# A routed mixture of experts on one core: slots filled by gathers from token order in place of scatters from the routing stage

## The chip, the cores and the metric

The kernel runs on one NeuronCore of a Trainium2 chip. The metric is the device time of one execution in microseconds (us), median of the runs. One further execution was profiled; it gives the rows below. Engines: PE (TensorE), DVE (VectorE), ACT (ScalarE), POOL (GpSimd), SP (SyncE); DMAs are issued from SP, ACT and POOL.

## The reference

Two batches of 1024 tokens, 512 features, fp32. An adaptive layer norm and an attention block with a memory term are added to x. Then, with a second modulated layer norm h:

```
logits = h @ gate_w                      # 8 experts
top_logits, top_idx = top_k(logits, 2); top_w = softmax(top_logits)
cw = zeros(T, 8).at[token, top_idx].add(top_w)
for e in range(8):
    out += cw[:, e:e+1] * ((silu(h @ w0[e]) * (h @ w1[e])) @ wo[e])     # 512 -> 1024 -> 512
x = x + gb * out
```

## The kernel before, in words

There are three blocks, each ended by all five engines together: `project_and_attend`, `route`, `experts`.

**Attention** (to 860 us) leaves x in SBUF. Beside it SP clears the DRAM arrays `slots_x` and `slots_y` (3 tiles at a time, L360 `clear_slots`), and expert 0's weights are split into a high and a low part and stored as `first_parts`.

**Routing** (L1165 to L1441). SP loads expert 0's parts (10 MB, L1198) and stores x to the output (4 MB, L1199). DVE finishes the layer-norm statistics of 16 token tiles (L1221 to L1226) and normalises each tile in two passes (L1236, L1247) into a ring of four buffers `h_tok`. PE transposes a tile (L1393), multiplies the gate matrix with it (L1403, gate stationary, result 8 x 128) and, for two tiles at a time, turns the result to 128 x 8 (L1412); ACT moves each result from PSUM (L1354, L1365) and keeps h in `m.q` (L1359). DVE then picks the two best experts of every token (L1267 to L1282) and adds the two one-hot vectors as `chosen`. PE ranks them: one product with a triangular matrix (L1435) and 16 with a matrix of ones (L1438) give, for every token and expert, how many tokens come before it. DVE (L1295 to L1332) makes of the counts the first tile of each expert, and of rank and start a slot number for each of a token's two choices. A slot tile is 128 slots of one expert; there are 39. POOL then writes each token row of `m.q` to its two slots in `slots_x`: 32 indirect DMAs of 128 rows (L1210), and waits for all.

**Experts** (L1476 to L1787). A loop over 39 slot tiles, two to a turn, no instruction of which depends on the routing except the choice of weights: `tile_expert[r]` (L1608) selects the weight buffer and which count of `weights_ready` must have come. ACT loads tile r+2 (`load_rows`, L1682) when it has copied tile r+1's transpose. PE order in step r: transpose of hidden(r-1), products with W0 and W1 for tile r (`widen`, L1621, 48 products), transpose of tile r+1 (`turn_rows`, L1603), products with Wo for tile r-1 (`narrow`, L1644, 24 products). POOL is the engine that splits each expert's weights into two parts: the second half of Wo (`cut_rest`, L1542 and L1544, buffer `rest_parts`), W0 and W1 (L1470, L1472; then `weights_ready`), and the first half of Wo (then `half_ready`). It works one expert ahead, in its own order: `cut_rest(0)`, then for e = 1 to 7 W0, W1, first half of Wo, `cut_rest(e)`. Weights lie in two buffers; buffer 1 takes up words 2 CUT to 4 CUT, its high part words 3 CUT to 4 CUT, with CUT = 10240 words a partition. SP loads the raw weights of expert e+1 once the last tile of expert e-1 has been narrowed (L1522). At the end POOL gathers the two result rows of each token and the sum is added to the output.

## Time and the profile before

| | us |
|---|---|
| runs | 1695.47, 1698.05, 1698.60 (median 1698.05) |
| the profiled execution, its own time | 1699.58 |
| its span, first to last instruction | 1697.8 |
| attention block | 0 to 860.5 |
| routing block | 860.5 to about 965 |
| experts, first transpose to last instruction | 967.8 to 1697.8 |
| PE busy | 1551.3 (91%) |

The span is cut into 40 slices in the page's second part; a digit is the busy share in tenths. All starts below are us from the span's start. A row with a lone number after the start time is a busy time; a bracket gives the idle time of that engine just before and who ended it.

### The profile page before, as it was taken

How to read it: one execution, taken by the hardware profiler on the slowest of the kernel's cores; microseconds unless marked ns; L12 is line 12 of the kernel's file. 1: busy time of each engine (PE TensorE's matmuls, PEld its weight loads, DVE VectorE, ACT ScalarE, POOL GpSimd, SP SyncE). 2: the span in 40 equal slices, each digit the busy share in tenths (PEclk: the TensorE clock that was granted, in tenths of full speed). 3: DMA queues.
4: the chain of work that ended last, by engine and by line, in shares of the span. 5: the costliest groups of instructions: out<-in, count | busy, mean ns of one | idle time of the engine just before them, and what ended most of it. 6: DMA issues, size and time to landing. Idle time of an engine off the chain costs nothing. (4 is left out here: it accounts for less than half of the span.)

```text
span 1697.8 us, 28551 instructions
## 1 busy us (share of the span) xinstructions
PE 1551.3 (91%) x10448; PEld 954.9 (56%) x10449; DVE 887.5 (52%) x1015; ACT 832.8 (49%) x1595; POOL 580.8 (34%) x387
## 2 busy tenths in 40 slices
PE   6888999999999999999964199999999999999994
PEld 2664333333333333333343188888888888888883
DVE  4545998999999999999553021111211112111115
ACT  3653788888888888888941012112112112112120
POOL 0355011252222222211102580538270808072855
PEclk8999999999999999999986599999999999999997
DMA  6354464445544555462273530404232314041436
GB/s 231 125 129 93 63 138 99 76 100 100 100 100 100 100 101 100 101 162 77 77 280 129 209 119 31 173 31 179 99 105 69 135 34 176 30 180 62 130 106 124
DMA packets 75087, 194.09 MB, mean 114 GB/s; under 512 B 10808, under 2 KB 13160, under 8 KB 73204
## 3 DMA queue, kind: packets, MB, share of 16 engines
q1 hardware_dynamic: 56340, 151.42, 33.2%
q0 software_dynamic: 7424, 20.98, 4.5%
q10 hardware_dynamic: 11232, 20.45, 3.6%
q8 instruction: 60, 0.98, 0.3%
q14 instruction: 31, 0.25, 0.1%
HBM read 123.29 MB, written 68.44 MB: 113 GB/s over the span
## 5 line engine op out<-in xcount | busy, mean ns | idle before, releaser
L820 DVE TENSOR_REDUCE arena<-psum 128x1 f32<-128x1024 f32 x512 | 625.0, 1221 | 67.9 <-PE psum L994 62.6
L701 ACT ACTIVATE arena<-psum 128x512 f32<-128x512 f32 x1024 | 555.9, 597 | 92.0 <-PE psum L1081 70.0
L1621 PE MATMUL psum<-w_parts,xT_parts 128*128 x1872 | 448.2, 395 | 2.9 <-DVE xT_parts L1745 1.7
L1621 PEld LDWEIGHTS psum<-w_parts,xT_parts 128*128 128x128 f32 x1872 | 346.8, 189 | 74.0 <-issue 3.5
L1097 PE MATMUL psum<-arena 128*32 128x256 f32 x4096 | 327.2, 391 | 9.0 <-ACT arena L673 8.5
L1081 PE MATMUL psum<-stack_q,stack_k 50*128 50x512 f32 x1024 | 266.0, 498 | 0.3 <-ACT arena L687 0.2
L994 PE MATMUL psum<-stack_k,stack_q 48*128 48x512 f32 x1024 | 214.4, 401 | 10.2 <-DVE arena L820 8.0
L1081 PEld LDWEIGHTS psum<-stack_q,stack_k 50*128 50x128 f32 x1024 | 103.3, 183 | 213.8 <-ACT arena L701 193.3
L1757 DVE TENSOR_TENSOR hidden<-hidden,psum 128x512 f32<-128x512 f32 x78 | 53.6, 687 | 295.7 <-PE psum L1621 295.7
L1751 DVE TENSOR_TENSOR hiddenT_parts<-psum,hiddenT_parts 128x512 fp32r<-128x512 f32 x78 | 53.8, 691 | 257.4 <-ACT hiddenT_parts L1702 257.4
L1097 PEld LDWEIGHTS psum<-arena 128*32 128x32 f32 x4096 | 82.0, 108 | 183.0 <-issue 122.2
L1472 POOL TENSOR_TENSOR w_parts<-w_raw,w_parts 128x4096 fp32r<-128x4096 f32 (+1 forms) x21 | 158.7, 7557 | 3.0
L1542 POOL CAST rest_parts<-rest_raw 128x2048 fp32r<-128x2048 f32 x8 | 15.2, 1895 | 332.6 <-DMA rest_raw<-in_wo 332.6
L449 POOL TENSOR_TENSOR shift_low<-arena,shift_high 16x128 fp32r<-16x128 f32 x32 | 14.2, 443 | 325.6 <-ACT arena L623 325.6
L1644 PE MATMUL psum<-w_parts,hiddenT_parts 128*128 x468 | 117.2, 399 | 7.9 <-issue 6.1
L1708 ACT COPY y_rows<-psum 128x512 f32<-128x512 f32 x39 | 22.8, 586 | 205.6 <-PE psum L1644 205.6
L1696 ACT ACTIVATE hidden<-psum 128x512 f32<-128x512 f32 x78 | 46.7, 598 | 140.2 <-PE psum L1621 140.2
L1644 PE MATMUL psum<-rest_parts,hiddenT_parts 128*128 128x512 f32 x468 | 112.5, 389 | 0.0
L994 PEld LDWEIGHTS psum<-stack_k,stack_q 48*128 48x128 f32 x1024 | 101.0, 187 | 20.2 <-DVE arena L820 12.5
L1702 ACT CAST hiddenT_parts<-psum 128x512 fp32r<-128x512 f32 x78 | 45.7, 587 | 125.4 <-PE psum L1631 97.8
L1688 ACT CAST xT_parts<-psum 128x512 fp32r<-128x512 f32 x39 | 22.9, 587 | 159.9 <-PE psum L1603 159.9
L1644 PEld LDWEIGHTS psum<-w_parts,hiddenT_parts 128*128 128x128 f32 x468 | 85.2, 188 | 26.4 <-issue 9.8
(182 smaller groups left out, 1339.2 us busy)
## 6 DMA issues: line engine op xcount, KB each, us to landing
w_raw<-in_w SPq DMA_DIRECT2D x14, 2048.0 KB, 9.7
stack_q<-q_parts SPq DMA_DIRECT2D x96, 256.0 KB
w_parts<-first_parts SPq DMA_DIRECT2D x2, 5120.0 KB, 22.9
slots_x<-arena SPq DMA_DIRECT2D x13, 768.0 KB, 3.8
slots_y<-arena SPq DMA_DIRECT2D x13, 768.0 KB, 6.8
x_rows<-slots_x ACTq DMA_DIRECT2D x39, 256.0 KB, 2.6
slots_y<-y_rows ACTq DMA_DIRECT2D x39, 256.0 KB, 2.1
rest_raw<-in_wo SPq DMA_DIRECT2D x8, 1024.0 KB, 6.2
```

The costliest lines, as they stand in the source:

```text
L701: nc.scalar.activation(probs[s % 2][:, half, h, :], unit_bank(unit), ACT.Exp, scale=DH ** -0.5).then_inc(unit_free, 1)
L820: nc.vector.tensor_reduce(peaks[:, g % 2, column:column + 1], slots[slot_of(p)].rearrange("p b n -> p (b n)"), AX, ALU.max, negate=True).t ...
L994: last = nc.tensor.matmul(slots[slot_of(p)][:, half, :], stack_q[g % BUFFERS][rows, c, head, s:s + P], stack_k[g % BUFFERS][rows, :], star ...
L1081: nc.tensor.matmul(unit_bank(unit + half), stack_k[u][rows, t * P:(t + 1) * P], stack_q[u][rows, c, h, :], start=True, stop=True).then_inc ...
L1097: last = nc.tensor.matmul(ps_out[32 * head:32 * head + 32, columns], values[g % 2][:, 4 * half + t, :], probs[s % 2][:, half, head, column ...
L1472: nc.gpsimd.tensor_tensor(low, raw, high, ALU.subtract)
L1621: last = nc.tensor.matmul(ps, xT[:, u, x_part, k, :], parts[:, buffer, at:at + CHUNK], start=k + p == 0, stop=k == KD - 1 and p == 2)
L1644: last = nc.tensor.matmul(ps_y, hiddenT_parts[c][:, h_part, k, :], w, start=c + k + p == 0, stop=c == 1 and k == 3 and p == 2)
L1696: nc.scalar.activation(hidden[:, c], ps_gate[c], ACT.Silu).then_inc(silu_ready, 1)
L1702: nc.scalar.copy(hiddenT_parts[c][:, HIGH], ps_hT[c].rearrange("p (k s) -> p k s", k=4)).then_inc(hT_ready, 1)
L1751: nc.vector.tensor_tensor(hiddenT_parts[c][:, LOW], ps_hT[c].rearrange("p (k s) -> p k s", k=4), hiddenT_parts[c][:, HIGH], ALU.subtract). ...
L1757: nc.vector.tensor_tensor(hidden[:, c], hidden[:, c], ps_up[c], ALU.mult).then_inc(hidden_ready, 1)
```

## The change

Part by part:

- `clear_slots`: only `slots_y` is cleared, 13 DMAs in groups 0 to 12 of attention; `slots_x` no more (before 26 DMAs).
- Normalising: the statistics of tiles 0 to 7 are used before those of tiles 8 to 15 are measured; both passes write to `m.q`, tile by tile, with no ring; ACT's copy to `m.q` is gone; ACT stores `m.q` to a new DRAM array `h_rows` in four DMAs of 1 MB.
- Logits: the transposed tile is the stationary operand, the gate the moving one, so the result is 128 x 8 at once; L1365, L1412 and the small copies of L1256 go, two copies remain. The loops on PE, ACT and DVE are unrolled.
- Idle products of 384 columns on PE, into an unused bank: six at the start, seven between the logits and the ranking.
- Ranking: one product with ones for the sums of the tiles, one with the triangular matrix; the prefix sum over 16 tiles is four adds on DVE.
- The token of each slot: DVE makes one-hot matrices of slot tile and slot row, PE multiplies them (32 products of bf16, 78 columns), and `token_of` holds the token of every slot; a slot without one gets token 0.
- POOL gathers tiles 0 and 1 from `h_rows` into `x_rows` in the routing block (no scatter). In the experts block it gathers the other 37 tiles in six groups (2, 4, 7, 7, 8, 9 tiles) into a ring of 20 tiles which lies at word 3 CUT, and copies each group to `slots_x` by one DMA from its own queue (`keep_group`). `cut_rest(0)` stands behind the first two groups, the cutting of expert 1 behind all six and their landing. ACT waits for a tile's group before it loads the tile.
- `choice`, `share`, `starts`, `tile_expert` are made after `slots_ready`.
- The constants are 129 columns wider.

```diff
-                    clear_slots(dram.slots_x, g)
-                else:
-                    for n in range(g - SLOT_TILES // 3, SLOT_TILES // 3, GROUPS - SLOT_TILES // 3):
-                        clear_slots(dram.slots_y, n)
+                    clear_slots(dram.slots_y, g)
...
-            pool.wait_ge(h_kept, TILES)
+            pool.wait_ge(h_stored, 16 * TILES // 4)
             pool.wait_ge(m.slots_ready, 1)
-            for i in range(TILES):
-                for j in range(2):
-                    nc.gpsimd.indirect_dma_start(
-                        out=dram.slots_x,
-                        out_offset=bass.IndirectOffsetOnAxis(ap=m.slots[:, j, i:i + 1], axis=0),
-                        in_=m.q[:, i, :], in_offset=None).then_inc(scattered, 16)
-            pool.wait_ge(scattered, 16 * 2 * TILES)
+            pool.wait_ge(x1_kept, 16)
+            for r in range(2):
+                gather_tile(nc, m, dram, r, m.x_rows[:, r, :]).then_inc(m.first_rows[r], 16)
...
+            first, second = slice(0, TPB), slice(TPB, TILES)
+            statistics(first)
+            measure(TPB, TPB + 4)
+            invert(0, first)
+            normalise(0, 4)
+            measure(TPB + 4, TILES)
+            statistics(second)
+            normalise(4, TPB)
+            invert(1, second)
+            normalise(TPB, TILES)
+            for half in range(2):
+                keep_logits(half)
+            own.sync()
...
+                own.done(nc.vector.memset(sums[n][:, 0:PAD + 1, :], 0.0))
+            own.sync()
 
             dve.wait_ge(ranked, 1)
-            own.done(nc.vector.tensor_copy(counts, ps_rank[:, TILES, :]))
-            own.sync()
-            own.done(nc.vector.tensor_tensor(over, counts[:, :, None].to_broadcast([P, EXPERTS, 16]),
+            own.done(nc.vector.tensor_copy(sums[0][:, PAD + 1:PAD + 1 + TILES, :], ps_sums))
+            own.sync()
+            for n in range(4):
+                here, there = sums[n % 2], sums[1 - n % 2]
+                own.done(nc.vector.tensor_tensor(there[:, PAD:PAD + TILES + 1, :], here[:, PAD:PAD + TILES + 1, :],
+                                                 here[:, PAD - 2 ** n:PAD + TILES + 1 - 2 ** n, :], ALU.add))
+                own.sync()
+            total_rows = sums[0][:, PAD + TILES, :]
...
+            own.done(nc.vector.tensor_tensor(masked_picks, picks,
+                                             base[:, None].to_broadcast([P, 2, TILES, EXPERTS]), ALU.mult))
+            own.sync()
+            own.done(nc.vector.tensor_reduce(slot_pair, masked_picks, AX, ALU.add))
+            own.sync()
+            own.done(nc.vector.tensor_tensor(m.slots[:, 0, :], slot_pair[:, 0, :], slot_pair[:, 1, :], ALU.min))
+            own.done(nc.vector.tensor_tensor(m.slots[:, 1, :], slot_pair[:, 0, :], slot_pair[:, 1, :], ALU.max))
+            own.sync()
+            own.done(nc.vector.tensor_scalar(slot_tile, m.slots[:, :, :], 7, None, ALU.logical_shift_right))
+            own.done(nc.vector.tensor_scalar(slot_row, m.slots[:, :, :], P - 1, None, ALU.bitwise_and))
+            own.sync()
+            H = [P, 2, TILES, SLOT_TILES]
+            own.done(nc.vector.tensor_tensor(tile_hits, slot_tile[:, :, :, None].to_broadcast(H),
+                                             m.tile_ids[:, None, None, :].to_broadcast(H), ALU.is_equal))
+            own.sync()
+            own.done(nc.vector.tensor_scalar(token_parts[:, :, :, 1, :], tile_hits, m.row_number, None, ALU.mult))
+            own.done(nc.vector.tensor_tensor(token_parts[:, :, :, 0, :], tile_hits,
+                                             m.tile_ids[:, None, 0:TILES, None].to_broadcast(H), ALU.mult))
+            for j in range(2):
+                for half in range(2):
+                    tiles = slice(half * TPB, (half + 1) * TPB)
+                    own.done(nc.vector.tensor_tensor(
+                        row_hits[:, j, tiles, :], slot_row[:, j, tiles, None].to_broadcast([P, TPB, P]),
+                        m.columns[:, None, :].to_broadcast([P, TPB, P]), ALU.is_equal))
+                    own.sync()
+                    dve.sem_inc(hits_ready, 1)
+            dve.wait_ge(tokens_found, 1)
+            own.done(nc.vector.tensor_copy(token_low, ps_token[:, 1, :]))
+            own.sync()
+            nc.vector.scalar_tensor_tensor(m.token_of[:, :], ps_token[:, 0, :], float(P), token_low,
+                                           ALU.mult, ALU.add).then_inc(m.slots_ready, 1)
...
+            def store_h(n):
+
+                act.wait_ge(h_ready, 4 * n + 4)
+                act.dma_start(h_rows[:, 4 * n:4 * n + 4, :], m.q[:, 4 * n:4 * n + 4, :]).then_inc(h_stored, 16)
+
+            h_rows = dram.h_rows.rearrange("(i p) d -> p i d", p=P)
+            find_std(0, slice(0, TPB))
+            for i in range(4):
+                turned(i)
+            find_std(1, slice(TPB, TILES))
+            store_h(0)
+            for i in range(4, TILES):
+                turned(i)
+                if i % 4 == 3:
+                    store_h(i // 4)
...
+            def stay_busy(products):
+
+                for _ in range(products):
+                    nc.tensor.matmul(core.psum[:, 7, 0:3 * P], m.ident, m.consts[:, 0:3 * P], start=True, stop=True)
+
             pe.wait_ge(m.gate_loaded, 16)
-
-            def turn_tile(i, u):
+            stay_busy(6)
...
+                    last = nc.tensor.matmul(ps_logits[i // TPB][:, i % TPB, :], hT[i % 2][:, k, :], m.gate[:, k, :],
+                                            start=k == 0, stop=k == KD - 1)
...
+            stay_busy(7)
             pe.wait_ge(chosen_ready, 1)
-            nc.tensor.matmul(ps_rank[:, 0:TILES, :], m.before, chosen[:, 0:TILES, :], start=True, stop=False,
-                             skip_group_check=True)
-            for i in range(TILES):
-                last = nc.tensor.matmul(ps_rank[:, i + 1:TILES + 1, :], m.ones[:, :],
-                                        chosen[:, i:i + 1, :].to_broadcast([P, TILES - i, EXPERTS]),
-                                        start=False, stop=i == TILES - 1, skip_group_check=True)
+            nc.tensor.matmul(ps_sums, m.ones, chosen, start=True, stop=True)
+            last = nc.tensor.matmul(ps_rank, m.before, chosen, start=True, stop=True)
             last.then_inc(ranked, 1)
+
+            for j in range(2):
+                for i in range(TILES):
+                    if i % TPB == 0:
+                        pe.wait_ge(hits_ready, 2 * j + i // TPB + 1)
+                    last = nc.tensor.matmul(ps_token, row_hits[:, j, i, :], token_parts[:, j, i, :, :],
+                                            start=j + i == 0, stop=j == 1 and i == TILES - 1)
+            last.then_inc(tokens_found, 1)
...
+            def gather_group(g):
+
+                first, end = ROW_GROUPS[g]
+                if first >= 22:
+                    pool.wait_ge(row_kept[g - 3], 16)
+                    pool.wait_ge(row_kept[g - 2], 16)
+                for r in range(first, end):
+                    gather_tile(nc, m, dram, r, m.row_ring[:, (r - 2) % RING_TILES, :]).then_inc(row_gathered[g], 16)
+
+            def keep_group(g):
+
+                first, end = ROW_GROUPS[g]
+                at = (first - 2) % RING_TILES
+                pool.wait_ge(row_gathered[g], 16 * (end - first))
+                pool.dma_start(slots_x[first:end].rearrange("r p d -> p r d"),
+                               m.row_ring[:, at:at + end - first, :]).then_inc(row_kept[g], 16)
+
+            gather_group(0)
+            gather_group(1)
+            keep_group(0)
+            keep_group(1)
             pool.wait_ge(half_ready, 1)
             cut_rest(0)
+            gather_group(2)
+            gather_group(3)
+            keep_group(2)
+            keep_group(3)
+            gather_group(4)
+            gather_group(5)
+            keep_group(4)
+            keep_group(5)
+            for g in (3, 4, 5):
+                pool.wait_ge(row_kept[g], 16)
...
+                for g, (first, end) in enumerate(ROW_GROUPS):
+                    if isinstance(r, int) and first <= r < end:
+                        act.wait_ge(row_kept[g], 16)
...
+            for j in range(1, 3):
+                step(2 * j, 0, True)
+                step(2 * j + 1, 1, True)
+            for g in (2, 3, 4, 5):
+                act.wait_ge(row_kept[g], 16)
+            with act.Fori(3, PAIRS - 1) as j:
...
+ROW_GROUPS = ((2, 4), (4, 8), (8, 15), (15, 22), (22, 30), (30, SLOT_TILES))
+RING_TILES = 20
+
+
+def gather_tile(nc, m, dram, r, to):
+    return nc.gpsimd.indirect_dma_start(
+        out=to, out_offset=None, in_=dram.h_rows,
+        in_offset=bass.IndirectOffsetOnAxis(ap=m.token_of[:, r:r + 1], axis=0))
...
+        m.row_ring = core.place("row_ring", 3 * CUT, [RING_TILES, D])
```

## Rows read from the trace of the kernel before

**Rows 1.** Windows from routing on: length, then busy us (count) by engine, clock, DMA, GB/s

```profile
860.50:919.70 59.20, 39.57 (x258) 29.59 (x258) 38.25 (x97) 22.79 (x44) 0.00 (x0) 0.77 0.63 249
919.70:967.80 48.10, 0.00 (x0) 0.00 (x0) 0.47 (x4) 0.00 (x0) 31.02 (x32) 0.50 0.49 184
```

**Rows 2.** Timeline of the routing block's start: start, us, engine, line

```profile
860.59 4.84 DVE L1221 BATCH_NORM_STATS2 stats<-x_tokens 128x6 f32<-128x512 f32 x8 [2.84 <-PEq L273]
...
865.47 0.18 DVE L1154 TENSOR_TENSOR mean<-stats 128x16 f32<-128x16 f32 x1
...
867.12 1.41 DVE L1236 SCALAR_TENSOR_TENSOR arena<-x_tokens,mean,mod 128x512 f32<-128x512 f32 x2
...
869.34 1.08 PE L1393 MATMUL psum<-consts,arena 128*128 128x128 f32 x4 [12.50 <-DVE arena L1247]
```

**Rows 3.** Timeline of PE over two token tiles in the middle of the loop

```profile
881.49 0.66 PE L1393 MATMUL psum<-consts,arena 128*128 128x128 f32 x4
...
882.07 1.04 PE L1403 MATMUL psum<-arena,gate 128*8 128x128 f32 x8
...
885.22 0.65 PE L1393 MATMUL psum<-consts,arena 128*128 128x128 f32 x4
```

**Rows 4.** Timeline from the last logits to the first scatter

```profile
902.23 0.17 DVE L1256 COPY arena<-psum 128x16 f32<-128x16 f32 x1 [1.85 <-PE psum L1412]
...
906.44 0.80 PE L1435 MATMUL psum<-arena,consts 128*128 128x128 f32 x2 [4.24 <-DVE arena L1285]
...
907.03 6.83 PE L1438 MATMUL psum<-arena,consts 128*128 128x128 f32 x32
...
913.90 0.17 DVE L1295 COPY arena<-psum 128x8 f32<-128x8 f32 x1 [6.78 <-PE psum L1438]
...
919.74 1.25 POOL L1210 DMA_INDIRECT slots_x<-arena,slots  x1 [59.57 <-DVEq L1332]
```

**Rows 5.** Groups by line: DVE durations by size (count, busy us, mean ns)

```profile
L1325 DVE TENSOR_TENSOR arena<-arena 128x128 f32<-128x128 f32 x2 | 0.6, 292 | 0.1
...
L820 DVE TENSOR_REDUCE arena<-psum 128x1 f32<-128x1024 f32 x512 | 625.0, 1221 | 67.9 <-PE psum L994 62.6
```

**Rows 6.** Timeline of the last scatter, the first row loads and the first transpose

```profile
959.25 0.96 POOL L1210 DMA_INDIRECT slots_x<-arena,slots  x1 [0.30 <-issue]
965.14 0.88 ACTq L1682 DMA_DIRECT2D x_rows<-slots_x  x2
967.81 0.72 PEld L1603 LDWEIGHTS psum<-consts,x_rows 128*128 128x128 f32 x4 [54.04 <-DMA x_rows<-slots_x]
```

**Rows 7.** Timeline of POOL at the experts' start

```profile
973.46 1.89 POOL L1542 CAST rest_parts<-rest_raw 128x2048 fp32r<-128x2048 f32 x1 [13.25 <-DMA rest_raw<-in_wo]
...
980.27 3.61 POOL L1470 CAST w_parts<-w_raw 128x4096 fp32r<-128x4096 f32 x1 [0.17 <-issue]
...
1005.92 1.90 POOL L1470 CAST w_parts<-w_raw 128x2048 fp32r<-128x2048 f32 x1 [0.17 <-issue]
```

**Rows 8.** Timeline of PE: first products of tiles 0 and 5, and narrow(5)

```profile
970.61 12.70 PE L1621 MATMUL psum<-w_parts,xT_parts 128*128 x48 [1.69 <-DVE xT_parts L1745]
...
1056.44 5.72 PE L1621 MATMUL psum<-w_parts,xT_parts 128*128 x24
...
1087.33 2.99 PE L1644 MATMUL psum<-w_parts,hiddenT_parts 128*128 x12 [1.03 <-issue]
```

**Rows 9.** Timeline near the end: POOL's only direct DMAs, two of 128 rows

```profile
1666.07 1.94 POOL L1565 DMA_DIRECT2D out<-arena  x2 [0.65 <-issue]
```

**Rows 10.** DMA issues: KB each, median us from issue to landing

```profile
out<-x_tokens SPq DMA_DIRECT2D x1, 4096.0 KB, 39.5
...
w_raw<-in_w SPq DMA_DIRECT2D x1, 2048.0 KB, 7.7
...
slots_y<-y_rows ACTq DMA_DIRECT2D x39, 256.0 KB, 2.1
```

**Rows 11.** A window while a weight load of 2 MB was in flight (columns as in the first group)

```profile
974.00:976.00 2.00, 2.00 (x10) 1.60 (x9) 0.00 (x0) 0.60 (x1) 1.84 (x2) 1.00 1.02 406
```

More of the change, by code:

```diff
@@ L1258, in _, with measure @@
-            normalise(0, own)
-            with dve.Fori(1, TILES // RING) as j:
-                normalise(j, Chain(dve, dve_own, own.count + (j - 1) * RING))
-            own.count += RING * (TILES // RING - 1)
-            for n in range(TILES // 2 - 2, TILES // 2):
-                keep_logits(n, n % 2)
-            dve.wait_ge(logit_used, TILES // 2)
+            def measure(first, last):
+                for i in range(first, last):
+                    own.done(nc.vector.bn_stats(m.stats[:, i, :], m.x[:, i, :]))
@@ new lines, in statistics, with invert, centre @@
+            def statistics(tiles):
+                own.sync()
+                mean_and_variance(nc, own, m, tiles)
+                nc.vector.tensor_scalar(m.var[:, tiles], m.var[:, tiles], EPS, None, ALU.add).then_inc(var_ready, 1)
+            def invert(half, tiles):
+                dve.wait_ge(std_ready, half + 1)
+                own.done(nc.vector.reciprocal(m.rstd[:, tiles], m.std[:, tiles]))
+                own.sync()
+            def centre(i):
+                own.done(nc.vector.scalar_tensor_tensor(m.q[:, i, :], m.x[:, i, :], m.mean[:, i:i + 1],
+                                                        m.mod[:, i // TPB, SCALE_B, :], ALU.subtract, ALU.mult))
@@ new lines, in finish, with normalise @@
+            def finish(i):
+                nc.vector.scalar_tensor_tensor(m.q[:, i, :], m.q[:, i, :], m.rstd[:, i:i + 1],
+                                               m.mod[:, i // TPB, SHIFT_B, :], ALU.mult, ALU.add).then_inc(h_ready, 1)
+            def normalise(first, last):
+                for i in range(first, last):
+                    centre(i)
+                    if i > first:
+                        dve.wait_ge(dve_own, own.base + own.count - 1)
+                        finish(i - 1)
+                own.sync()
+                finish(last - 1)
@@ new lines, in keep_logits @@
+            def keep_logits(half):
+                tiles = slice(half * TPB, (half + 1) * TPB)
+                dve.wait_ge(logit_psum, TPB * (half + 1))
+                own.done(nc.vector.tensor_copy(lg[:, tiles, :], ps_logits[half]))
+            first, second = slice(0, TPB), slice(TPB, TILES)
[6 more added lines that the diff above has]
+            normalise(4, TPB)
@@ L1306, in _ @@
             own.sync()
-            own.done(nc.vector.tensor_copy(m.starts[:, :], starts_f))
+            own.done(nc.vector.tensor_tensor(base, base, starts_f[:, None, :].to_broadcast(R), ALU.add))
+            own.sync()
[3 more added lines that the diff above has]
+            own.done(nc.vector.tensor_reduce(slot_pair, masked_picks, AX, ALU.add))
@@ L1402, in logits @@
                 for k in range(KD):
-                    last = nc.tensor.matmul(ps_across[u // 2][:, u % 2 * P:(u % 2 + 1) * P], m.gate[:, k, :],
-                                            hT[u % 2][:, k, :], start=k == 0, stop=k == KD - 1)
-                last.then_inc(across_psum, 1)
-            def turn_logits(n, bank):
-                pe.wait_ge(across_ready, n + 1)
-                wait(pe, logit_used, n - 1)
-                for t in range(2):
-                    last = nc.tensor.matmul(ps_logits[bank][:, t, :], across[bank][:, t * P:(t + 1) * P],
-                                            m.ident[0:EXPERTS, 0:EXPERTS], start=True, stop=True)
-                last.then_inc(logit_psum, 1)
@@ L1416, in ring @@
-            def ring(j):
-                i, first = RING * j, isinstance(j, int)
-                for u in range(RING):
-                    turn_tile(i + u, u)
-                    if not first or u:
-                        logits(i + u - 1, (u - 1) % RING, 2 * j + (u + 1) // 2 - 1)
-                    if u == 1 and not first:
-                        turn_logits(2 * j - 1, 1)
-                    if u == 3:
-                        turn_logits(2 * j, 0)
-            ring(0)
-            with pe.Fori(1, TILES // RING) as j:
-                ring(j)
@@ L1441, in _ @@
-            last.then_inc(ranked, 1)
+                    last = nc.tensor.matmul(ps_logits[i // TPB][:, i % TPB, :], hT[i % 2][:, k, :], m.gate[:, k, :],
+                                            start=k == 0, stop=k == KD - 1)
+                last.then_inc(logit_psum, 1)
+            turn_tile(0)
+            for i in range(1, TILES):
+                turn_tile(i)
+                logits(i - 1)
+            logits(TILES - 1)
+            stay_busy(7)
+            pe.wait_ge(chosen_ready, 1)
```

172 lines of the change are left out of this document (66 added, 106 removed).

## The prediction

> **What bounds the kernel now.** I read the windows first: between attention and the experts lie 59.2 us of routing and then 48.1 us in which PE does nothing at all and only POOL works [rows 1]. Then the timelines of those stretches. The reader is to see three chains, one behind the other: normalising and logits, from 860.6 to 902.2 [rows 2, 4]; picking, ranking and slot numbers, one engine at a time, to the first scatter at 919.74 [rows 4]; and 32 scatters at (959.25 - 919.74) / 31 = 1.27 us each, their landing, the row loads and the first transpose at 967.81 [rows 6]. From there PE is the bound: tile 5's products begin at 1056.44 [rows 8], 88.6 us after the first transpose. POOL has slack there: its expert 1 halves of W0 and W1 are cut at 1005.9 [rows 7], 50.5 us before tile 5 needs them. That tile 5 is expert 1's first follows from the wait of 1.03 us before its narrow [rows 8]: such a wait for freshly cut weights comes only at a change of expert. This slack of 50.5 us is what the change spends.
>
> **The change, part by part.** All times are in the profiled execution's, whose own time is 1699.6; the median of the runs is 1.5 less.
>
> *Attention.* 13 clears of 768 KB fewer on SP's queue, none moved to a place where one waits; DVE's 625 us of peaks [rows 5] and PE beside them pace this block, so zero. The wider constants are 66 KB: at the 406 GB/s of [rows 11] 0.2 us at most. Taken as zero.
>
> *Normalising and logits.* Before, the first h was ready at 869.3 [rows 2]: 8 measurements (4.84), statistics (865.47 to 867.1), two passes. Now the statistics of tiles 0 to 7, already measured, start at 860.6: 1.1 us, ACT's root comes under four measurements of 0.605 us, so centring starts at 864.4 and h(0) is there at 866.5. DVE needs 1.41 for two passes less overlap, 1.33 a tile [rows 2]: h(3) at 869.9, then four measurements and statistics (3.5), h(4) at 875.5, h(8) 881.2, h(15) 889.8. PE needed 3.73 us for two tiles [rows 3]: start to start 0.58 for a tile's transposes and about 0.97 for its logits, 1.55 together; what is left, 0.6, is the turning of two tiles. The new logits have the same eight products with a 128-column weight load and 8 moving columns; at full clock four transposes show 0.66 with both [rows 3], so eight cost 0.9 to 1.3; I take the old 1.04. PE then does 1.55 a tile from tile 4 on: last logits at 895.1, copied at 895.3, against 902.4. **7.1 us less.** Four stores of 1 MB enter ACT's queue (0.44 us of issue each by [rows 6], ACT has one copy of 0.6 in 1.55, so no cost). They share the DMA engines with 14.7 MB that took 39.5 us [rows 10], 0.37 MB a us: 18.9 MB land by about 912, before the slots; POOL's and SP's waits for them cost nothing, with 4 us of cover.
>
> *Idle products.* Six at the start lie where PE waited for h(0). Seven after the logits end about as `chosen` comes; at worst the ranking waits 0.5 us. Both bounds small.
>
> *Ranking.* Picking is unchanged, 4.0 us, `chosen` at 899.3. Then 2 + 32 instructions took 906.44 to 913.90, 7.46 us, of which the first two 0.80 [rows 4]. Four remain: 1.2. **6.3 less**; ranked at 900.5.
>
> *DVE behind it.* Before 4.8 us from 913.9 to the last slot number, and 1.0 to POOL's first issue [rows 4]. Now, with 0.29 at 128 elements and 1.22 at 1024 [rows 5], so 0.16 + 1.04 for each 1000 elements, and 0.03 between dependent ones: copy 0.3, four adds 1.3, counts to starts 1.3, base 0.3, picks and reduce of 256 0.9, slots 0.3, tile and row 0.3, tile hits of 1248 1.5, two token parts 2.9 (at least 1.5), four row hits of 1024 5.0, the last eight products and their latency 1.2 (0.8 to 1.7), token number 0.4. Together 15.7, **10.6 more** (8.5 to 12); POOL issues at 917.0 instead of 919.7.
>
> *Scatters to gathers.* POOL issues two gathers; the first takes 1.25 and lands some 2.6 later, by 920.8. DVE has 4.2 us left (shares, starts, tile_expert), to 920.1, and the block ends about 920.7. First transpose 921.2 instead of 967.8. **46.6 us less** (43 to 49).
>
> *POOL in the experts.* Its own order decides. From 920.7: six gathers of 1.265, to 928.3. A copy back of n tiles is a POOL DMA with 128 n rows. The only POOL direct DMAs there are took 1.94 for two of one tile [rows 9]. The bounds are 0.9 whatever n, and 0.97 n; for the six, 5 and 36 us. I take 0.5 + 0.35 n, 16 in all, nearer the lower end, since ACT's two issues together took only 0.88 [rows 6] and a part must be fixed. Copies 0 and 1 wait for the gathers' landing (931.0) and end at 932.9; `cut_rest(0)`, 973.46 to 980.27 [rows 7] less its wait, 6.7, to 939.6; narrow(0) stands behind 96 products (2.8 + 12.7 + 11.4 us after the first transpose [rows 6, 8]), so at 948. ACT waits for group 0 before it can do gate(0,0); the group lands at about 932, PE wants the result behind 48 products, at 936.7: hidden. 14 gathers, 957.3; copies 2 and 3 to 963.2; group 4 waits for copy 2 to land. 1.8 MB: at 2 MB in 7.7 us [rows 10] 964.8. 17 gathers 21.5, 986.3; copies 4 and 5 to 993.3, and both must land, 4.46 MB. Bounds: 2 MB in 7.7 us gives 17, 406 GB/s [rows 11] gives 11 us; I take 15 and 1 for the receipt, 1002. Then W0 and W1, 980.27 to 1005.9 [rows 7], 25.5: ready at 1027.5. Tile 5 wants them at 921.2 + 88.6 = 1009.8. **PE stands still for 17.7 us**, once, and restarts cold: after the long idle time of before, 48 products took 12.70 where twice 5.72 is usual [rows 8], **1.3 more**. What is queued behind the wait: narrow(4), ACT and DVE of that step, the loads for expert 2 on SP; all shift with PE. The later experts keep their distance, with the same small wait as in [rows 8], so no second stall.
>
> By the Trainium skill, "DMA: Bandwidth & Descriptors", section "Anatomy of one DMA — SWDGE (gpsimd) path", the generation of descriptors is small until there are many, and a POOL DMA takes about 2.0 us plus its bytes over 436 GB/s. As an estimate from that page the last two copies would land 12.2 us after 986.3, the stall be 12 to 14, and the sum 1667; no row here shows a POOL DMA of more than 128 rows.
>
> **Sum.** 1699.6 - 46.6 + 17.7 + 1.3 = 1672.0 in the profiled execution's time, 1670.5 for the median.
>
> **The rivals.**
> 1. *Cheap copies.* 0.9 us of POOL each, transfers at 406 GB/s: group 4 starts at 961.7, all is landed at 995.3, weights ready at 1020.8, stall 11. For it: [rows 11]. Against: SP's loads and the row loads share the engines. Time 1663. Chance 0.17.
> 2. *POOL pays for every 128 rows.* At 0.97 a tile the copies cost 20 us more and hide about 9 of the waits: stall 29, 1682. At the scatters' 1.27, another 11: 1693. For it: [rows 9]. Chance 0.15.
> 3. *The other side: a copy holds POOL until it is drained.* If the queue takes only some hundred rows at a time, each tile costs its 2.1 us of landing [rows 10], 78 us for 37 instead of 16, less 10 of waits that this covers: weights ready about 1079, stall 70, 1723. It decides once the stall passes 45, that is from about 1.4 us a tile on. For it: nothing shows POOL with a long queue. Against: the scatters went out every 1.27 us, faster than a landing. Chance 0.08.
> 4. *Routing is shortened less:* PE at half clock through the logits, or POOL's wait for `x1_kept` and `h_stored`. At half clock four transposes took 1.08 instead of 0.66 [rows 2, 3], 1.0 us a tile for some five tiles; or stores landing at 920: 5 us, 1676. Chance 0.05.
> 5. *The work does not go beside the experts,* it only moves: no change, 1698. Stall and gain would have to agree within 3 us. Chance 0.03.
> The forecast itself: 0.52, with 1664 to 1680 of its own.
>
> **The numbers.** A measurement of this kernel tells 0.2% (3.4 us) from no change. Faster: cases 1, 2, 4 and the forecast, 0.89; the same 0.03; slower 0.08. The range reaches from rival 1 with the routing's upper bound, 1661, to rival 2 at the scatters' pace, 1692; outside lie rival 3, rival 5 and the tails, some 0.17.
>
> **What would show it.** The first transpose at 921 (46.6), ranking of four products in about 1.2 us, the row hits on DVE at 1.22 each, the first gather at 917. In the experts: POOL without a pause from gathers to copies, the copy durations for 4, 7 and 9 tiles (they give the price per tile), W0's cut for expert 1 starting at 1002, and one PE idle time of about 18 us before tile 5's first product, cold clock behind it. Wrong would be: no such idle time (then copies and transfers are far cheaper, or the ring free earlier), a second one at another expert, or a first transpose later than 926.

## The result and the profile after

The changed kernel takes 1704.93 us (median of 6 runs, 1700.14 to 1708.31), the kernel before on the same chip 1698.33 (6 runs): ratio 1.0039, 95% interval 1.0027 to 1.0052. It is **slower by 0.4%** where 1670.5 was forecast. The profiled execution took 1705.56, its span is 1703.7 (before 1697.8): 5.9 us more. Three stretches of the span make that up:

| stretch | before | after | difference | forecast |
|---|---|---|---|---|
| span's start to the first transpose of tile 0 | 967.8 | 934.6 | -33.2 | -46.6 |
| from there to tile 5's first product | 88.6 | 125.3 | +36.6 | +17.7 |
| from there to the end | 641.4 | 643.8 | +2.4 | +1.3 |

So both large terms were too hopeful, by 13.4 and by 18.9 us. First the routing block. PE's timeline after (start, us, engine, line, idle time before in brackets), against [rows 2 to 4]:

```profile
869.57 0.96 PE L1437 MATMUL psum<-gate,arena 128*128 128x8 f32 x8
...
874.31 1.11 PE L1430 MATMUL psum<-consts,arena 128*128 128x128 f32 x4 [2.49 <-DVE arena L1244]
...
892.39 1.72 PE L1437 MATMUL psum<-gate,arena 128*128 128x8 f32 x8
893.95 1.09 PE L1430 MATMUL psum<-consts,arena 128*128 128x128 f32 x4
894.84 1.72 PE L1437 MATMUL psum<-gate,arena 128*128 128x8 f32 x8
...
902.20 3.42 PE L1437 MATMUL psum<-gate,arena 128*128 128x8 f32 x16
905.47 7.22 PE L1420 MATMUL psum<-consts 128*128 128x384 f32 x14
912.52 0.39 PE L1449 MATMUL psum<-arena,consts 128*128 128x128 f32 x2
...
926.89 0.70 PE L1457 MATMUL psum<-token_parts,arena 128*128 128x78 bf16 x8 [0.68 <-DVEq L1346]
```

Tiles 0 to 3, right behind the six idle products, run as fast as forecast or faster: their eight logits take 0.96. Then PE waits 2.49 us for DVE, and from tile 4 on a tile takes 894.84 - 892.39 = 2.45 us, where 1.55 was forecast. Four transposes take 1.09, which is what they took at half clock in [rows 2], not the 0.66 of [rows 3]. The windows show it (length, busy us and count of PE, PEld, DVE, ACT, POOL, then granted clock, DMA share, GB/s):

```profile
866.00:870.00 4.00, 3.76 (x29) 3.08 (x27) 4.00 (x8) 1.30 (x3) 0.00 (x0) 0.99 1.11 481
...
882.00:890.00 8.00, 8.00 (x41) 8.00 (x40) 6.54 (x11) 1.75 (x3) 0.00 (x0) 0.50 0.93 330
890.00:898.00 8.00, 8.00 (x41) 8.00 (x41) 0.00 (x0) 2.22 (x4) 0.00 (x0) 0.50 1.05 409
```

In the first window, over tiles 0 to 3, the granted clock is 0.99, the 2.4 GHz level. In the two later ones PE and its weight loads are busy all the time, DVE is done by the last, and the granted clock is 0.50, the 1.2 GHz level: it fell in PE's pause and did not come back for the twelve tiles 4 to 15. Then seven idle products (14 records) hold PE for 7.22 us; `chosen` is there at 909.85, and the ranking begins at 912.52.

In the experts the page's clock line shows the dip in the 25th slice, and PE's line shows one stall with its place:

```profile
PEclk8999999999999999999965896999999999999997
...
L1674 PE MATMUL psum<-w_parts,xT_parts 128*128 x1872 | 454.3, 399 | 32.4 <-POOLq L1491 30.0
```

PE's timeline there, with its waits, against [rows 8]:

```profile
934.64 1.09 PE L1656 MATMUL psum<-consts,x_rows 128*128 128x128 f32 x4 [7.05 <-PEq L1196]
...
954.32 0.69 PE L1684 MATMUL psum<-consts,hidden 128*128 128x128 f32 x4 [3.55 <-DVE hidden L1817]
955.73 8.52 PE L1674 MATMUL psum<-w_parts,xT_parts 128*128 x24 [0.72 <-DVE xT_parts L1805]
...
1059.90 0.79 PE L1674 MATMUL psum<-w_parts,xT_parts 128*128 x1 [29.98 <-POOLq L1491]
```

And POOL's, the chain that this stall waits for (against [rows 7]):

```profile
928.93 1.22 POOL L1855 DMA_INDIRECT x_rows<-h_rows,token_of  x1 [69.42 <-DVE token_of L1350]
...
934.94 0.94 POOL L1855 DMA_INDIRECT row_ring<-h_rows,token_of  x1 [3.51 <-POOLq L1196]
...
944.29 0.80 POOL L1580 DMA_DIRECT2D slots_x<-row_ring  x1 [2.15 <-DMA row_ring<-h_rows,token_of]
950.17 0.80 POOL L1580 DMA_DIRECT2D slots_x<-row_ring  x1 [5.08 <-DMA row_ring<-h_rows,token_of]
950.97 1.90 POOL L1561 CAST rest_parts<-rest_raw 128x2048 fp32r<-128x2048 f32 x1
962.71 4.61 POOL L1563 TENSOR_TENSOR rest_parts<-rest_raw,rest_parts 128x2048 fp32r<-128x2048 f32 x1 [9.84 <-issue]
968.14 1.04 POOL L1855 DMA_INDIRECT row_ring<-h_rows,token_of  x1 [0.83 <-issue]
...
994.01 1.02 POOL L1855 DMA_INDIRECT row_ring<-h_rows,token_of  x1 [4.08 <-DMA slots_x<-row_ring]
...
1015.08 0.94 POOL L1580 DMA_DIRECT2D slots_x<-row_ring  x1
1019.93 1.02 POOL L1580 DMA_DIRECT2D slots_x<-row_ring  x1 [3.91 <-DMA row_ring<-h_rows,token_of]
1031.20 3.60 POOL L1488 CAST w_parts<-w_raw 128x4096 fp32r<-128x4096 f32 x1 [10.25 <-DMA slots_x<-row_ring]
1037.82 8.80 POOL L1490 TENSOR_TENSOR w_parts<-w_raw,w_parts 128x4096 fp32r<-128x4096 f32 x1 [3.03 <-issue]
```

What to see: the copies themselves cost POOL 0.80 to 1.04 each, for 2 tiles as for 9. The long item is the 9.84 us between the two instructions of `cut_rest(0)`. Nothing stands there but `pool.drain()` (L1562). In the kernel before the whole of `cut_rest(0)`, with the same drain and no DMA of POOL's in flight, took 6.8 us from its start to the next cut [rows 7]. From the experts' start to the weights ready POOL needs 1059.5 - 934.2 = 125.3 us, 106.8 forecast:

| part of POOL's chain | forecast | after |
|---|---|---|
| to the end of `cut_rest(0)` | 18.9 | 33.1 |
| 14 gathers | 17.7 | 18.2 |
| copies 2, 3, and the wait before group 4 | 7.5 | 8.5 |
| 17 gathers | 21.5 | 21.1 |
| copies 4, 5, until landed | 15.7 | 16.1 |
| W0 and W1 of expert 1 | 25.5 | 28.3 |

The rows of the copies agree only because two misses cancel there: POOL issues them for less than forecast and waits longer for rows to land. Copies 4 and 5 were to take 7.0 us of issue and 8.7 of landing; they took 2.0 of issue, 3.9 of waiting for group 5's rows, and 10.2 from the end of the last issue to its landing.

### The profile page after: what moved, and what is told of

It reads as the page before. It is cut to its first block and busy times, and to the rows that moved or that the text cites. A ratio compares the mean times of both kernels' runs of the same rounds, so it can differ in the third digit from the quotient of the medians.

```text
span 1703.7 us, 28347 instructions
## 1 busy us (share of the span) xinstructions
PE 1573.1 (92%) x10444; PEld 976.3 (57%) x10445; DVE 897.4 (53%) x1032; ACT 822.5 (48%) x1572; POOL 592.3 (35%) x400
## 5 line engine op out<-in xcount | busy, mean ns | idle before, releaser
L1674 PE MATMUL psum<-w_parts,xT_parts 128*128 x1872 | 454.3, 399 | 32.4 <-POOLq L1491 30.0
L1674 PEld LDWEIGHTS psum<-w_parts,xT_parts 128*128 128x128 f32 x1872 | 350.7, 191 | 105.9 <-issue 33.3
L1753 ACT ACTIVATE hidden<-psum 128x512 f32<-128x512 f32 x78 | 46.6, 598 | 166.2 <-PE psum L1674 166.1
L991 PEld LDWEIGHTS psum<-stack_k,stack_q 48*128 48x128 f32 x1024 | 101.1, 187 | 19.0 <-DVE arena L817 12.2
L1697 PEld LDWEIGHTS psum<-rest_parts,hiddenT_parts 128*128 128x128 f32 x468 | 87.9, 188 | 18.2
```

The costliest lines, as they stand in the source:

```text
L991: last = nc.tensor.matmul(slots[slot_of(p)][:, half, :], stack_q[g % BUFFERS][rows, c, head, s:s + P], stack_k[g % BUFFERS][rows, :], star ...
L1674: last = nc.tensor.matmul(ps, xT[:, u, x_part, k, :], parts[:, buffer, at:at + CHUNK], start=k + p == 0, stop=k == KD - 1 and p == 2)
L1697: last = nc.tensor.matmul(ps_y, hiddenT_parts[c][:, h_part, k, :], w, start=c + k + p == 0, stop=c == 1 and k == 3 and p == 2)
L1753: nc.scalar.activation(hidden[:, c], ps_gate[c], ACT.Silu).then_inc(silu_ready, 1)
```

## The experiments

Twelve kernels, each beside the kernel before on the same chip. "Kept" is a group's copy from the ring to `slots_x`.

**1. No idle products.**

```diff
-            stay_busy(6)
...
-            stay_busy(7)
```

> The changed kernel without its 13 idle products. Theory A (the clock stays low in the logits because of the shape of their products, idle products before and behind do not help): the logits keep 2.45 us a tile at clock 0.5, the ranking starts right behind chosen, 2.6 us earlier, and the whole is 2 to 3 us shorter, about 1702. Theory B (the idle products hold the clock up): first tiles and ranking get slower and the time rises by 2 us or more.

1705.10 us, ratio 1.0043 (1.0027 to 1.0058): the time of the changed kernel. Now all 16 tiles run at 0.50, with 2.45 us each (windows, columns as above):

```profile
866.00:874.00 8.00, 7.34 (x35) 6.97 (x36) 7.86 (x19) 1.95 (x4) 0.00 (x0) 0.50 1.04 446
874.00:882.00 8.00, 8.00 (x40) 8.00 (x40) 7.96 (x14) 2.26 (x5) 0.00 (x0) 0.50 0.97 417
```

So the six idle products at the start did raise the clock, for tiles 0 to 3 and no further. That gained nothing, since DVE sets when tile 4 can begin: its transposes start 14.8 us after attention's end (POOL's last instruction there) in both kernels. From attention's end to the first transpose of the experts it takes 73.2 us instead of 75.1: the ranking no longer waits. These 2 us do not show in the total, whose interval is about as wide. With narrow logits the 13 idle products gain nothing and cost nothing that the total shows.

**2. One idle product in each tile, between its transposes and its logits.**

```diff
                 turn_tile(i)
+                stay_busy(1)
                 logits(i - 1)
```

> One idle product of 384 columns more in each token tile, between the transposes and the logits. Theory A (8-column products leave the clock low): the clock is 1.0 in the logits, a tile takes about 1.8 us instead of 2.45 with more work in it, the last logits end 8 us earlier, the seven idle products take 2.4 instead of 7.2, and the whole is 9 to 12 us shorter, about 1694. Theory B (the clock is low there for another reason, such as full DMA queues): a tile takes 3.1 us and the time rises by about 8 us.

1722.99 us, 1.0145 (1.0128 to 1.0162): 18 us slower than the changed kernel. PE's timeline, two tiles:

```profile
903.17 1.49 PE L1420 MATMUL psum<-consts 128*128 128x384 f32 x2
904.45 1.71 PE L1437 MATMUL psum<-gate,arena 128*128 128x8 f32 x8
906.02 1.09 PE L1430 MATMUL psum<-consts,arena 128*128 128x128 f32 x4
906.90 1.49 PE L1420 MATMUL psum<-consts 128*128 128x384 f32 x2
```

A tile takes 3.73 us at half clock from tile 5 on; 1694 was expected of a clock raised this way. Up to there the clock was full; it fell to 0.50 at 876, with PE busy before and after: its last pause, of 1.14 us, had ended at 874.1. Work added between the small products did not hold the clock; it was only more work.

**3. Logits with 128 moving columns.** The gate is repeated 16 times along the free axis; only the first 8 columns are used.

```diff
-                    last = nc.tensor.matmul(ps_logits[i // TPB][:, i % TPB, :], hT[i % 2][:, k, :], m.gate[:, k, :],
+                    last = nc.tensor.matmul(ps_wide[i // TPB][:, i % TPB:i % TPB + 16, :], hT[i % 2][:, k, :],
+                                            m.gate[:, k:k + 1, :].to_broadcast([P, 16, EXPERTS]),
```

> The logits' moving operand is the gate repeated 16 times, 128 columns instead of 8, the other 120 results unused; the same number of instructions. Theory A (columns moved per tile decide the clock): clock 1.0, 1.55 us a tile, last logits at about 895, 10 us earlier, ranking 2.6 us less on top, the whole about 12 us shorter, 1693. Theory B (weight loads or DMA decide it): half clock, 2.9 us a tile, 5 us longer.

1692.81 us (10 runs), 0.9961 (0.9948 to 0.9973): 12 us less than the changed kernel. PE's timeline and the window (columns as above):

```profile
876.20 1.12 PE L1431 MATMUL psum<-consts,arena 128*128 128x128 f32 x4 [3.19 <-DVE arena L1245]
...
889.99 1.06 PE L1438 MATMUL psum<-gate,arena 128*128 128x128 f32 x8
...
891.32 1.06 PE L1438 MATMUL psum<-gate,arena 128*128 128x128 f32 x8
```

```profile
882.00:890.00 8.00, 8.00 (x75) 8.00 (x74) 8.00 (x13) 3.52 (x6) 0.00 (x0) 1.00 0.96 358
```

Sixteen times the columns, and each group of eight products is faster than in the changed kernel: 1.06 instead of 1.72, at clock 1.00. (At full clock eight narrow ones took 0.96, so the columns themselves cost 0.1.) In this kernel too the clock fell to 0.50 while PE waited for DVE before tile 4, 3.19 us; here it was back at 0.99 by 879, in the changed kernel never. From start to start a tile takes 1.33 us. The first transpose comes at 921.28, where the prediction had put it, in part by luck: the tile is shorter than its 1.55 and the block's end longer than its 4.2. The DMA engines carry as much as after the change (0.96 and 358 GB/s here, 0.93 and 330 there), so their load is not what held the clock down. The stall before tile 5 is 33.66 us instead of 29.98: from the first transpose to tile 5's first product it is 125.7 us (125.3 in the changed kernel), since POOL's chain is as long and only starts earlier, and PE gets to tile 5 some 3 us sooner.

**4. The copy of group 1 behind `cut_rest(0)`.**

```diff
             keep_group(0)
-            keep_group(1)
             pool.wait_ge(half_ready, 1)
             cut_rest(0)
+            keep_group(1)
```

> The copy back of group 1 is moved behind cut_rest(0). Theory C (a drain on POOL waits for the DMAs that POOL has issued): the pause of 9.8 us inside cut_rest(0) falls below 3, the gathers of group 2 start about 8 us earlier, PE's stall before tile 5 shrinks as much, the whole is 5 to 8 us shorter. Theory D (the pause is a slow CAST or a port held by something else): the pause stays near 10 us and the time is the same.

1697.01 us (10 runs), 0.9994 (0.9981 to 1.0008): 8 us less than the changed kernel. POOL's and PE's timelines:

```profile
948.31 4.52 POOL L1563 TENSOR_TENSOR rest_parts<-rest_raw,rest_parts 128x2048 fp32r<-128x2048 f32 x1 [4.75 <-issue]
```

```profile
1047.45 7.49 PE L1674 MATMUL psum<-w_parts,xT_parts 128*128 x24 [22.12 <-POOLq L1491]
```

The drain now takes 4.75 instead of 9.84, the wait of 5.08 before copy 1 is gone too, and the stall is 22.12 instead of 29.98. So the pause belongs to what was issued just ahead of the drain, and most of what is saved there comes off the stall. The landings say more. In the changed kernel the copy of group 1, issued at 950.17, took 12.1 us to land: 962.3, and the drain ends at 962.7. Here the copy of group 0 lands at 940.83 + 7.0 = 947.8, and the drain ends at 948.3. In experiments 6 to 9 the drain ends 0.4 to 0.5 us behind the last landing of POOL's own DMAs as well. The drain waits until they have landed, which is also why it is still 4.75 and not below the 3 that was expected.

**5. ACT loads tile 2 behind both gates,** so that it does not stand at group 0's copy before it.

```diff
-            turned_rows(0, 0)
+            turned_rows(0, 0, False)
...
+            load_rows(2, 0)
```

> ACT loads tile 2 behind both gates of tile 0, so that its wait for the first copy back holds up nothing. Theory E (POOL's chain to expert 1's weights sets tile 5): PE reaches tile 5 about 6 us earlier and stands still about 36 instead of 30 us, the time is the same within 0.2%. Theory F (PE's early delay is paid in full): 6 us shorter, 1699.

1706.09 us, 1.0046 (1.0027 to 1.0066): no change against the changed kernel. PE's early wait of 3.55 is gone, but waits of 1.69 and 2.48 came in its place; the second ends at 969.59, right behind `cut_rest(0)`, which is done at 969.25. PE gets to tile 5 94.2 us after the first transpose instead of 95.3, where about 6 us less were expected, and the stall is 32.39:

```profile
1063.15 7.21 PE L1674 MATMUL psum<-w_parts,xT_parts 128*128 x24 [32.39 <-POOLq L1491]
```

So the edit took only 1.1 of PE's 6.6 us of delay away and does not test the rest. That the delay costs nothing while POOL decides is read from the changed kernel's trace: PE was there at 1029.9, the weights at 1059.5.

**6. 17 gathers left out and expert 1's weights cut ahead of the last copies,** which write other data.

```diff
-            gather_group(4)
-            gather_group(5)
-            keep_group(4)
-            keep_group(5)
...
+                if e == 1:
+                    for g in (4, 5):
+                        first, end = ROW_GROUPS[g]
+                        pool.dma_start(slots_x[first:end].rearrange("r p d -> p r d"),
+                                       m.w_parts[:, 1, 1, 0:(end - first) * D].bitcast(F32).rearrange(
+                                           "p (r d) -> p r d", d=D)).then_inc(row_kept[g], 16)
```

> Leaves out the gathers of tiles 22 to 38, whose rows are filled with copies of weights, and cuts W0 and W1 of expert 1 ahead of those two copies. Theory E: weights are ready about 1020, before PE needs them at 1030, the stall of 30 us and the cold restart of 2.4 go, time about 1672. If the stall had another cause (raw weights late, port), it stays above 10 us.

1671.94 us, 0.9849 (0.9821 to 0.9877), the 1672 expected:

```profile
1027.06 5.74 PE L1678 MATMUL psum<-w_parts,xT_parts 128*128 x24
```

Tile 5's products start without a wait, and the difference to the changed kernel is 33 us: from the first transpose to tile 5 it takes 93.4 us instead of 125.3, and 1.7 less from there to the end. That is what it costs that POOL's chain ends too late. The traffic of the 17 gathers is gone too, but it can have held PE up little: PE gets to tile 5 1.8 us sooner.

**7. The copies issued from SP,** among expert 1's weight loads; POOL cuts W0 once group 4 is kept, W1 once group 5 is.

```diff
-            load_weights(sp, m, dram, 1, (W0, W1, WO_HALF))
+            keep_group(0)
+            keep_group(1)
+            load_weights(sp, m, dram, 1, (W0,))
+            load_weights(sp, m, dram, 1, (W1,))
+            keep_group(2)
+            keep_group(3)
+            keep_group(4)
+            keep_group(5)
+            load_weights(sp, m, dram, 1, (WO_HALF,))
...
```

> The six copies back are issued from SP, among the loads of expert 1, in place of POOL, and W0 is cut when group 4 has landed, W1 when group 5 has. Theory E: POOL no more waits for gathers and copies to land, except at a drain; its 37 gathers end about 1000, weights ready about 1036, stall 6 us, time about 1681. If transfers and not POOL's queue are the limit, the stall stays above 20 us and the time above 1693.

1679.54 us, 0.9888 (0.9849 to 0.9927): 25 us less than the changed kernel. The drain in `cut_rest(0)` takes 2.67 us with POOL's gathers alone in flight. The stall is 11.61. POOL's timeline and a window over the copies:

```profile
979.93 0.94 POOL L1862 DMA_INDIRECT row_ring<-h_rows,token_of  x1 [11.90 <-DMA slots_x<-row_ring]
```

```profile
950.00:970.00 20.00, 18.93 (x89) 15.67 (x90) 4.05 (x6) 3.74 (x8) 13.27 (x15) 1.00 1.00 379
```

POOL waits 11.90 us for the copy of group 2. It stands behind 4 MB of weights, and SP waits for each of the two loads to land: it issues the copy at 970.44, some 4 us after the group's rows had landed, and the copy itself takes some 9 us. The DMA engines are busy without a gap (share 1.00).

**8. As 7, with the copy of group 2 between the loads of W0 and W1.**

```diff
             load_weights(sp, m, dram, 1, (W0,))
-            load_weights(sp, m, dram, 1, (W1,))
             keep_group(2)
+            load_weights(sp, m, dram, 1, (W1,))
```

> As e7, but SP issues the copy of group 2 between the loads of W0 and W1 instead of behind both. POOL waited 11.9 us for that copy. Theory E: group 4's gathers start about 8 us earlier, the stall of 11.6 us falls to about 4, time about 1672. If the DMA engines themselves are the limit (busy share 0.94 to 1.0 in e7), the wait only moves to the last groups, and the time stays within 3 us of e7's 1679.5.

1678.21 us, 0.9871 (0.9851 to 0.9892): the same as 7, where 1672 was expected. The wait of 11.90 became one of 5.26 before group 4 and one of 9.81 before group 5:

```profile
973.77 0.94 POOL L1862 DMA_INDIRECT row_ring<-h_rows,token_of  x1 [5.26 <-DMA slots_x<-row_ring]
...
993.29 0.94 POOL L1862 DMA_INDIRECT row_ring<-h_rows,token_of  x1 [9.81 <-DMA slots_x<-row_ring]
```

Another order on the queue moves the wait; what is left of the stall (9.45) I read as the amount of data in these 60 us. Experiments 10 and 12 take 4 and 2 MB out of it.

**9. The edits of 8, 3 and 5 together.**

> As e8, with the logits of e3 (128 columns moved) and ACT's load of e5. The gain of e3 in the routing block (15 us, no part of it in the experts) adds: time 15 us below e8, about 1657. If the two overlap (PE earlier, so a longer stall) it gains less than 8.

1664.28 us, 0.9799 (0.9782 to 0.9816). 1657 was expected, from an 8 of 1672; the gain over 8 came as expected. 14 us less than 8, as 3 alone gave 12: the shorter routing and the shorter POOL chain add. Stall 10.83.

**10. As 9, W0 and W1 of expert 1 loaded in the routing block.**

```diff
+            sp.wait_ge(h_stored, 16 * TILES // 4)
+            sp.wait_ge(hT_psum, TILES)
+            load_weights(sp, m, dram, 1, (W0, W1))
```

> As e9, with the raw W0 and W1 of expert 1 loaded in the routing block, where the DMA queues are idle (share 0.00 to 0.09 from 906 to 934), once m.q is stored and transposed. Theory E with DMA as the limit: 4 MB fewer beside the gathers, which land sooner; no stall before tile 5, weights ready 5 to 10 us sooner than in e9, time about 1652. If POOL's own queue is the limit: same as e9.

1667.76 us, 0.9808 (0.9787 to 0.9829), no better than 9, where 1652 was expected. The stall fell to 5.28, but attention's end to the first transpose rose from 58.7 to 67.2 us: POOL's wait at the block's end grew from 3.5 to 11.0 us:

```profile
928.93 0.94 POOL L1866 DMA_INDIRECT row_ring<-h_rows,token_of  x1 [11.02 <-POOLq L1197]
```

The experts began only when both loads were in. That is this edit's own doing: `load_weights` makes SP wait for each load to land, and SP issued the second at 918.86.

**11. As 3, without idle products** (the edits of 3 and 1).

> e3 without the idle products. Theory A (the columns that the logits themselves move decide the clock): the clock is 1.0 from about tile 6 on as well, first transpose within 2 us of e3's, counted from the end of attention, time within 3 us of 1692.8. If the idle products start the high clock and the logits only hold it: half clock throughout, 12 us or more longer.

1690.20 us, 0.9951 (0.9935 to 0.9968): each of 3 and 11 lies in the other's interval. Clock 1.00 from 866 to 882 without them. With wide logits they are not needed: here the clock rose by itself behind the first logits, which ran at 0.50, and the pause of 1.77 us before tile 4 did not lower it. With narrow logits and no idle products (experiment 1) it never rose.

**12. As 9, with only W0 loaded in the routing block.**

```diff
+            sp.wait_ge(h_stored, 16 * TILES // 4)
+            sp.wait_ge(hT_psum, TILES)
+            sp.dma_start(m.w_raw[1][:, 0:MATRIX].rearrange("p (k n) -> p k n", n=HIDDEN),
+                         dram.w0[1].rearrange("(k p) n -> p k n", p=P)).then_inc(m.w_dma[1], 16)
```

> As e9, with only the raw W0 of expert 1 loaded in the routing block, and nobody waiting there for it (in e10 the block's end waited for W1 until 928). Theory E with the DMA engines as the limit: the block ends as in e9 (first transpose about 59.5 us after the end of attention), 2 MB fewer beside the gathers, the stall falls from 10.8 to about 5 us, time about 1659. If the first row gathers suffer from the load, the first transpose is 2 us or more later and the gain is lost.

1663.27 us (6 runs), 0.9800 (0.9773 to 0.9827): the same as 9; 1659 was expected. Attention's end to the first transpose is 59.2, the stall 7.62. With 10.83, 7.62 and 5.28 in 9, 12 and 10, the stall falls with each 2 MB taken out of the experts' first stretch; in the total no gain over 9 is clear of noise. 9 and 12 are the fastest of the complete kernels, 2.0% under the kernel before and 2.4% under the changed one; 3, 7, 8, 10 and 11 beat both as well.

## Why the prediction was wrong, point by point

**Sign.** The forecast had a gain of 46.6 against a price of 19.0 and called it faster. Measured are 33.2 against 39.0. The mechanism was the forecast's (work leaves the routing block, POOL's slack of 50.5 us is spent, one stall before tile 5, POOL without the weights in time), and two sizes in it were off. The gain of 33.2 lies outside the prediction's 43 to 49. The stall of 30 us is the 29 of rival 2, but by chance: that rival's cause, a price for every 128 rows copied, did not come true.

**"The new logits ... at full clock ... PE then does 1.55 a tile."** This step failed. I took the full clock of [rows 3], where PE had 128 moving columns in its transposes and logits, for a stream whose logits had 8. The durations were not wrong for full clock: tiles 0 to 3 had it and took less than 1.55. But the clock fell while PE waited for DVE before tile 4, and the narrow stream did not bring it back: 0.50 and 2.45 us a tile for the twelve tiles from 4 to 15, and the last logits end at 905.6 instead of 895.1. The width is shown as the cause with idle products (the changed kernel against 3) and without them (1 against 11). Rival 4 named half clock, priced for five tiles at 5 us and given 0.05; it was twelve tiles and 10.5 us. With the next point and a later block's end it makes the 13.4, after what ranking and DVE gave back. Attention ended 0.7 us earlier than before, so the routing block alone missed by 14.1.

**"Seven after the logits end about as `chosen` comes; at worst the ranking waits 0.5 us."** It waited 912.5 - 909.85 = 2.7 us, since the idle products took 7.22 us at mostly half clock. Experiment 1 confirms about 2 in the block; in the total they do not show.

**Ranking, DVE behind it, first gather.** Ranking took 0.6 us (1.2 forecast), DVE's chain from the ranking to the token numbers 14.8 (15.7), the row hits 1.22 each for 1024 elements. These steps held. **The block's end** did not: from the first gather to the first transpose it took 5.7 us, 4.2 forecast. I had counted the landing of the first gather; the second, issued at 930.46, landed at 934.0, and the experts begin at 934.2.

**"0.5 + 0.35 n, 16 in all" for the six copies.** Too dear: 0.80 to 1.04 each, 5.6 in all. Rival 1's bound of 0.9 whatever n was the right one, and rivals 2 and 3 fell: POOL pays neither for rows nor for landing when it issues. What the copies cost came elsewhere:

**"`cut_rest(0)` ... 6.7."** This step failed, and it is half of the second error. I moved `cut_rest(0)` behind six gathers and two copies and charged it its own work. It holds a drain between its two instructions, which the prediction put at nothing, and that took 9.84 us, until copy 1 had landed. Ahead of it stands a wait of 5.1 us before copy 1, whose last gather took 8.7 us to land beside SP's weight loads; in experiment 7, with these loads issued behind copy 1, it took 5.1. Later come 2.8 more in expert 1's cuts, whose first drain took 3.03 (28.3 instead of 25.5). Together to the end of `cut_rest(0)` 33.1 instead of 18.9; experiment 4 takes back 9.4 of them from first transpose to tile 5 (115.9 against 125.3 us) and 8 of the total.

**The transfers.** Groups 4 and 5 landed 16.1 us after the last gather was out, 15.7 forecast; the table above shows how two misses cancel in that. By the Trainium skill, "DMA: Bandwidth & Descriptors", section "Anatomy of one DMA — SWDGE (gpsimd) path", I had estimated 12.2 from 2.0 us plus bytes over 436 GB/s. The trace does not agree for this place: the last copy, of 2.36 MB, took 11.1 us from its issue at 1019.93, where the same fit gives an estimate of 7.4, with the copy of group 4 in flight beside it until about 1024.7 and ACT's row transfers. The measured number decides.

**"ACT waits for group 0 ... the group lands at about 932 ... hidden."** It landed at 951, ACT waited 15.3 us, and PE came 6.6 us late to tile 5. This miss had no effect on the time: the weights came 30 us later still.

**The tail.** One stall, no second one, and 2.4 us more from there to the end than before, where 1.3 were put down to the cold restart. Right in kind.

**What stays open.** Why idle products with 384 columns between small ones (2) do not hold the clock while wider logits (3) do; the two streams differ in more than one way and no run separates them. And what a drain costs when all has landed: see the last section.

## What to carry to other kernels

Turning a product round so that its moving operand becomes narrow can cost more than it saves: look at the granted clock of the stretch whose durations you borrow, and at the moving columns it had. Before work is moved past an engine's own barriers, list the drains in the code behind it; a drain that cost nothing gets a price when that engine has DMAs of its own in flight, and putting the DMAs on another queue removes what they cause (9.84 to 2.67 us in experiment 7, where the gathers stayed). Slack on a helper engine is spent by its whole chain (waits, drains, block end), not by its busy time, which here was 72 of 125 us.

## What the runs showed of the hardware that was not expected

- **Narrow products and the clock.** Eight moving columns: PE and its weight loads recorded busy without a gap, granted clock 0.50, for the twelve tiles behind PE's pause and, without idle products, for all 16. Once up (0.99), the clock carried tiles 0 to 3 with eight columns. 128 columns: down to 0.50 in PE's pause, back at 0.99 behind the first tile that follows, then 1.00, with DMA share as high. The recorded busy share does not tell which level is granted.
- **A drain on POOL behind its own DMAs.** 9.84 us with a copy of 1 MB in flight, 4.75 with one of 0.5 MB, 2.67 with gathers alone; each time it ended 0.4 to 0.5 us behind the last landing. With all of them landed it still took 3.03 after 31 gathers and 4 copies, 2.69 after 31 gathers, 1.48 after 14 gathers and 2 copies. That it grows with the number of DMAs since the last drain is read from these, and was not isolated.
- **Direct DMAs from POOL** cost it 0.80 to 1.04 us to issue for 256 to 1152 rows of 2 KB; gathers go out every 1.25 us.
- **A block's end.** POOL stood 3.5 us at it, until its second gather had landed. The 11.0 us of experiment 10 are no price of the block's end: SP's own instructions wait there for both loads. No run shows whether it waits for loads of SP's that are still in flight.
